# Moving the linear recurrence of a fused recurrence-and-experts kernel to earlier units, with its input rotations on VectorE

## The chip, the cores and the metric

The kernel runs on the 8 cores of one Trainium2 chip. Each core computes 512 of the 4096 tokens, with all weights, and the cores don't talk to each other. The metric is the device time in microseconds of the slowest core.

## What is computed

The input x has 16 sequences of 256 tokens with 128 features. After a layer norm, two branches are added to x. One is a diagonal complex recurrence over time (a linear recurrent unit) with an input matrix B, an output matrix C and a skip term; the other a mixture of 64 experts (8 chosen for each token, each expert 88 wide) with two shared experts.

```python
x = L0_attn_inputs
xn = _layernorm(x, axis=-1)
x = x + _L0_attn_ref(xn, ...) + _L0_ffn_ref(xn, ...)
# recurrence
diag_lambda = jnp.exp(-nu + 1j * theta)
Bu = jnp.einsum('hd,btd->bth', B_norm, inputs_c)
h = diag_lambda * h + bu_t
out = jnp.einsum('bth,dh->btd', hs, C_complex).real + inputs * D_skip
# experts
expert_out = jax.vmap(lambda gw_, uw_, dw_: _mlp(x, gw_, uw_, dw_))(Wg, Wu, Wd)
routed = jnp.einsum('eth,te->th', expert_out, rw)
shared = _mlp(x, Sg, Su, Sd)
out = (routed + shared).reshape(B, S, H)
```

## The kernel before

Features lie on the partitions, the core's 512 tokens in the free dimension. The experts' hidden rows are dealt out into 46 *units* of 128 rows (two of the shared experts, then 11 groups of four units), so one unit holds some rows of every expert. A unit u has a gate product and an up product (each 128x128 weights by 128x512 tokens), a Silu of the gate, the up product times the tokens' expert weights (`up`), their product (`product`, the unit's hidden tile `hid`), and a down product that is summed up in the PSUM bank p_y over all units.

All products are close to full float32: weights and tokens are split into a high and a low part in float32r, and `three_passes` (L976 to L981) does high by high, low by high and high by low. The downs of the units 0 to 9 and 42 to 45 are plain float32 products instead (L1035), which needs no split of `hid`. Where `hid` is split, ScalarE writes the high part (`hi`, L646) and the low part comes from GpSimd (`lo`, L525) or, for the units in `DVE_LO` (even units from `FOUR_GATES` on), from VectorE (`unit_lo`, L894); the units of `DVE_LO` keep their product in the gate's PSUM bank until then.

Each engine's instructions stand in an order that is written out by hand, unit by unit, with small tables that say behind which unit a further step stands. Engines meet through semaphores alone. TensorE does gate and up of unit u, then the down of unit u - 7 to u - 4 (`DOWN_TRAIL`; five behind for most units). A gate waits until its bank is free (`wait_bank_free`): until the product of the unit that had the bank before is done, or its low part for units of `DVE_LO`. Gates rotate over three banks up to unit `FOUR_GATES` - 1, over four from there on, the fourth being p_s (`GATE_BANK`, L186); ups rotate over three.

The weights of groups 4 to 9 come by transfers that GpSimd issues: the first (`high_part`, L487) brings a rounded copy, ScalarE negates it (`negate`, L622), and the second (`low_part`, L492) adds the weights to that, which leaves the low part. They stand in GpSimd's queue between its low parts; group i's gate waits for the second.

The recurrence h = lambda h + Bu is made real by turning the input backward in time, scanning with the decay |lambda| alone, and turning the states forward. Its steps lie between those of the units:

- ScalarE: the angles (`angle`, `turns`, `whole_turns`), the sine and cosine tables (`sine`, `cosine`, `drive_tables`), the copy of the two input products out of p_s (`drive_out`), the decay table, the high parts of the states.
- TensorE: `drive` computes the imaginary and then the real part of B x into p_s, behind the downs in `DRIVE_BEHIND`; the second waits until the first has been copied. `join`, near the end, multiplies the states by C.
- GpSimd: the clamp of the angles, four input and four output rotations (products with the tables, L539), the low parts of the states.
- VectorE: two angle steps (L903), the sums of the rotated parts (`rotated`, L911), four scans (L919: two parts, two sequences), and `carry` (L924), which adds the skip term to x.

The tables that place them are `between` on GpSimd (L581), and one `recurrence` each on ScalarE (L702) and VectorE (L927).

Of the kernel before, what the change touches and what calls it, by code (L numbers as in the profile page):

```python
# [46 lines left out]
ROTATE = ["re_cos", "im_sin", "im_cos", "re_sin", "out_re_cos", "out_im_sin", "out_re_sin", "out_im_cos"]  # L47
ROTATE_SUM = ["in_re", "in_im", "h_re", "h_im"]
# [7 lines left out]
def build(nc, x_tok, x_feat, small, shared_down, lru_mats, routed, out):  # L56
# [34 lines left out]
    with ctx:  # L91
# [70 lines left out]
        def part(k):  # L162
# [22 lines left out]
        FOUR_GATES = 16  # L185
        GATE_BANK = [u % BANKS if u < FOUR_GATES else (1, 2, 0, 2 * BANKS)[u % 4] for u in range(U)]  # L186
# [28 lines left out]
        rates_step, angle_step, rotate_step, rotate_sum = (  # L215
            sem(s) for s in ("rates_step", "angle_step", "rotate_step", "rotate_sum"))

        drive_ready, drive_moved, tables_ready, decay_ready, scan_ready = (
            sem(s) for s in ("drive_ready", "drive_moved", "tables_ready", "decay_ready", "scan_ready"))
# [213 lines left out]
        def _(pool):  # L433
# [94 lines left out]
            def clamp():  # L528

                after(pool, angle_step, ANGLE, "less_b")  # L530
                pool.tensor_scalar(angles[:, 2, :], angles[:, 2, :], 3.1415925, -3.1415925, ALU.min,
                                   ALU.max).then_inc(angle_step, 1)

            def rotation(name, out_, a, b):

                k = ROTATE.index(name)
                if k:
                    pool.wait_ge(rotate_step, k)
# [3 lines left out]
            def re_cos():  # L542
                pool.wait_ge(drive_moved, 2)
                pool.wait_ge(tables_ready, 1)
                rotation("re_cos", A, RE, gcos_t)

            def im_sin():
                rotation("im_sin", B, IM, gnsin_t)

            def im_cos():  # L550
                rotation("im_cos", C, IM, gcos_t)

            def re_sin():
                rotation("re_sin", S, RE, gnsin_t)
# [14 lines left out]

            def state_lo(k):  # L570
# [26 lines left out]
        def _(act):  # L597
# [27 lines left out]
            def drive_out(k):  # L625

                act.wait_ge(drive_ready, k + 1)
                act.copy((IM, RE)[k], p_s[:, :]).then_inc(drive_moved, 1)

# [38 lines left out]
            def angle():  # L668

                after(act, rates_step, RATES, "powers")  # L670
# [12 lines left out]
            def decay_table():  # L683
                act.activation(decay[:, :], time_t[:, :], ACT.Identity, scale=0.0, bias=col(DECAY)).then_inc(
                    decay_ready, 1)
# [25 lines left out]
            for u in range(U):  # L711
# [6 lines left out]
                if u in DRIVE_OUT_SLOTS:  # L718
                    drive_out(DRIVE_OUT_SLOTS.index(u))
# [10 lines left out]
        def _(dve):  # L730
# [174 lines left out]
            def rotated(name):  # L905

                a, b, op, last = {"in_re": (A, B, ALU.subtract, "im_sin"), "in_im": (C, S, ALU.add, "re_sin"),
# [266 lines left out]
```

## Time and profile before

| what | value |
|---|---|
| two runs | 118.30 and 123.91 us, median 121.11 us |
| the profiled execution | 118.02 us |
| its span on the slowest core | 116.2 us (114.9 to 116.2 us over the cores) |
| TensorE matmuls busy | 111.7 us, 96% of the span |
| VectorE busy | 88.7 us, 76% |
| ScalarE busy | 69.7 us, 60% |
| GpSimd busy | 75.8 us, 65% |

The span runs from the first to the last instruction of one core. Busy time is an average over a head (norm, routing, first weights), the loop over the units, and a tail, so an engine with 76% can still be full in one stretch. In the rows, PE is TensorE, DVE VectorE, ACT ScalarE, POOL GpSimd; a row's duration overlaps the next one's start a little, so the step from start to start is the cost in a queue. Matmul records have a modelled end: their starts are what to go by.

### The profile page before, as it was taken

How to read it: one execution, taken by the hardware profiler on the slowest of the kernel's cores; microseconds unless marked ns; L12 is line 12 of the kernel's file. 1: busy time of each engine (PE TensorE's matmuls, PEld its weight loads, DVE VectorE, ACT ScalarE, POOL GpSimd, SP SyncE). 2: the span in 40 equal slices, each digit the busy share in tenths (PEclk: the TensorE clock that was granted, in tenths of full speed). 3: DMA queues.
4: the chain of work that ended last, by engine and by line, in shares of the span. 5: the costliest groups of instructions: out<-in, count | busy, mean ns of one | idle time of the engine just before them, and what ended most of it. 6: DMA issues, size and time to landing. Idle time of an engine off the chain costs nothing.

```text
span 116.2 us, 1499 instructions; the slowest of 8 cores (114.9 to 116.2 us)
## 1 busy us (share of the span) xinstructions
PE 111.7 (96%) x451; PEld 82.8 (71%) x451; DVE 88.7 (76%) x177; ACT 69.7 (60%) x122; POOL 75.8 (65%) x82
## 2 busy tenths in 40 slices
PE   5999999999999999999999999989999999999990
PEld 2377788366566688887878788757878888887760
DVE  0789993998442467875986999999899799998431
ACT  4059998254338599599787685495646853843000
POOL 4427899979393197996879883419648789752000
PEclk9999988888899999999999999999999999999999
DMA  2999970004478784996998999846900000000002
GB/s 82 157 338 283 331 264 35 0 0 120 156 254 288 101 169 99 205 186 128 237 207 235 205 173 218 195 92 91 185 0 0 0 0 0 0 0 0 0 0 90
DMA packets 3895, 14.89 MB, mean 128 GB/s; under 512 B 432, under 2 KB 1200, under 8 KB 3888
## 3 DMA queue, kind: packets, MB, share of 16 engines
q0 software_dynamic: 1728, 9.44, 37.2%
q1 hardware_dynamic: 2160, 5.37, 15.7%
q8 instruction: 3, 0.05, 0.2%
q14 instruction: 4, 0.03, 0.1%
HBM read 14.54 MB, written 0.26 MB: 127 GB/s over the span
## 4 chain that ended last, share of the span: by engine, by line
PE 62%; DVE 10%; DMA 7%; ACT 6%; POOL 6%; issue 5%; DVEq 0%; POOLq 0%
PE p_y L1035 10%; DMA w_hi<-routed 7%; PE p_g L979 6%; PE p_u L981 5%; PE p_u L979 5%; PE p_u L980 5%; PE p_g L981 5%; PE p_g L980 5%; POOL hid_lo L525 4%; PE p_y L959 3%; DVE up_w L785 3%; PE p_y L980 3%; PE p_y L979 3%; PE p_y L981 3%; ACT hid_hi L646 2%
## 5 line engine op out<-in xcount | busy, mean ns | idle before, releaser
L785 DVE TENSOR_TENSOR up_w<-p_u,weight_T 128x512 f32<-128x512 f32 x41 | 28.0, 683 | 11.3 <-PE p_u L981 9.2
L634 ACT ACTIVATE p_g<-p_g 128x512 f32<-128x512 f32 x34 | 19.9, 586 | 26.0 <-PE p_g L981 26.0
L525 POOL TENSOR_TENSOR hid_lo<-hid,hid_hi 128x512 fp32r<-128x512 f32 x19 | 25.4, 1370 | 12.5 <-ACT hid_hi L646 12.5
L979 PE MATMUL p_g<-x_hi,w_hi 128*128 128x512 f32 x36 | 16.9, 470 | 0.5 <-DVE hid_lo L894 0.5
L979 PE MATMUL p_u<-x_hi,w_hi 128*128 128x512 f32 x43 | 17.4, 404 | 0.0
L981 PE MATMUL p_u<-x_lo,w_hi 128*128 128x512 f32 x43 | 17.3, 402 | 0.0
L980 PE MATMUL p_u<-x_hi,w_lo 128*128 128x512 f32 x43 | 17.2, 401 | 0.0
L480 POOL TENSOR_TENSOR w_lo<-raw_w,w_hi 128x512 fp32r<-128x512 f32 x11 | 14.5, 1329 | 1.1 <-ACT w_hi L604 1.0
L800 DVE TENSOR_TENSOR hid<-p_g,up_w 128x512 f32<-128x512 f32 x20 | 13.8, 689 | 1.1 <-PE p_y L1035 0.6
L981 PE MATMUL p_g<-x_lo,w_hi 128*128 128x512 f32 x36 | 14.5, 402 | 0.0
L980 PE MATMUL p_g<-x_hi,w_lo 128*128 128x512 f32 x36 | 14.4, 399 | 0.0
L980 PE MATMUL p_y<-hid_hi,w_lo 128*128 128x512 f32 x32 | 12.7, 397 | 0.0
L979 PE MATMUL p_y<-hid_hi,w_hi 128*128 128x512 f32 x32 | 12.6, 394 | 0.0
L981 PE MATMUL p_y<-hid_lo,w_hi 128*128 128x512 f32 x32 | 12.5, 392 | 0.0
L894 DVE TENSOR_TENSOR hid_lo<-p_g,hid_hi 128x512 fp32r<-128x512 f32 x13 | 8.9, 684 | 4.7 <-ACT hid_hi L646 4.7
L646 ACT CAST hid_hi<-hid 128x512 fp32r<-128x512 f32 x19 | 11.5, 610 | 0.0
L1035 PE MATMUL p_y<-hid,raw_w 128*128 128x512 f32 x20 | 10.7, 627 | 0.0
L979 PEld LDWEIGHTS p_g<-x_hi,w_hi 128*128 128x128 f32 x36 | 6.9, 192 | 4.8 <-issue 1.3
L981 PEld LDWEIGHTS p_u<-x_lo,w_hi 128*128 128x128 f32 x43 | 8.3, 193 | 2.0
L980 PEld LDWEIGHTS p_u<-x_hi,w_lo 128*128 128x128 f32 x43 | 8.3, 192 | 1.9
L979 PEld LDWEIGHTS p_u<-x_hi,w_hi 128*128 128x128 f32 x43 | 8.2, 191 | 1.9
L492 POOL DMA_DIRECT2D w_lo<-routed x6 | 5.7, 942 | 5.9 <-ACT w_lo L622 5.9
(179 smaller groups left out, 212.3 us busy)
## 6 DMA issues: line engine op xcount, KB each, us to landing
w_hi<-routed POOLq DMA_DIRECT2D x6, 768.0 KB, 6.5
w_lo<-routed POOLq DMA_DIRECT2D x6, 768.0 KB, 8.2
raw_w<-routed SPq DMA_DIRECT2D x4, 768.0 KB, 9.3
raw_w<-routed SPq DMA_DIRECT2D x3, 256.0 KB, 5.3
x_in<-x_tok SPq DMA_DIRECT2D x2, 128.0 KB, 2.6
raw_lru<-lru_mats SPq DMA_DIRECT2D x1, 256.0 KB, 8.3
x_res<-x_feat SPq DMA_DIRECT2D x1, 256.0 KB, 12.3
y_feat<-early_up SPq DMA_DIRECT2D x2, 128.0 KB, 1.9
```

The lines of the kernel that those rows point to most:

```text
L480: pool.tensor_tensor(block_part(b, 1), raw_block(b), block_part(b, 0).bitcast(F32), ALU.subtract).then_inc(w_lo_ready, 1)
L492: pool.dma_start(group_parts(i, 1), group_source(i), accum_op=ALU.add).then_inc(low_summed[i], 16)
L525: pool.tensor_tensor(hid_parts[1][:, u % RING, :], hid[:, u % RING, :], hid_parts[0][:, u % RING, :].bitcast(F32), ALU.subtract).then_inc( ...
L634: act.activation(early_silus[u][0:rows(u), :] if u < EARLY else gate, gate, ACT.Silu).then_inc(silu_ready, 1)
L646: act.copy(hid_parts[0][:, u % RING, :], hid_place(u)).then_inc(hi_ready, 1)
L785: dve.tensor_tensor(up_w[:, u % UP_RING, :], banks[UP_BANK[u]][:, :], weight_T[:, :], ALU.mult).then_inc(up_ready, 1)
L800: dve.tensor_tensor(hid_place(u), banks[GATE_BANK[u]][:, :], up_w[:, u % UP_RING, :], ALU.mult).then_inc(hid_ready, 1)
L894: dve.tensor_tensor(hid_parts[1][:, u % RING, :], hid_place(u), hid_parts[0][:, u % RING, :].bitcast(F32), ALU.subtract).then_inc(lo_dve, 1)
L979: pe.matmul(out_, w_hi, m_hi, start=start, stop=False)
L980: pe.matmul(out_, w_lo, m_hi, start=False, stop=False)
L981: return pe.matmul(out_, w_hi, m_lo, start=False, stop=stop)
L1035: pe.matmul(p_y[:, :], full_down(u), hid_place(u), start=first, stop=last).then_inc(y_done, 1)
```

## The change

Eight things change. The angle steps, tables, rotations, sums, scans and states move to the units 8 to 33 (11 to 41 before). The input products are no longer copied out of p_s by ScalarE: VectorE multiplies them by the tables straight out of PSUM (`rotate_in`), the last of the four in place, and subtracts in place (`input_sum`); the scans of the real part read p_s. The clamp goes from GpSimd to VectorE. Three sums (`in_im`, `h_re`, `h_im`) go from VectorE to GpSimd. The two drives stand behind downs 8 and 10 in place of 6 and 8, and the second waits for VectorE's second rotation. The first gate in p_s waits for the two scans that read it. Four gate banks, and VectorE's low parts, begin at unit 20 in place of 16, with the banks in another rotation, so the low parts of 16 and 18 go to GpSimd. The carry goes from unit 41 to 12.

```diff
-        FOUR_GATES = 16
-        GATE_BANK = [u % BANKS if u < FOUR_GATES else (1, 2, 0, 2 * BANKS)[u % 4] for u in range(U)]
+        FOUR_GATES = 20
+        GATE_BANK = [u % BANKS if u < FOUR_GATES else (2, 0, 1, 2 * BANKS)[u % 4] for u in range(U)]
...
                 if banks[bank] is p_s:
-                    eng.wait_ge(drive_moved, 2)
+                    eng.wait_ge(scan_ready, NSEQ)
...
+            def rotated(name):
+
+                a, b, op, last = {"in_im": (C, S, ALU.add, "re_sin"), "h_re": (A, B, ALU.add, "out_im_sin"),
+                                  "h_im": (C, S, ALU.subtract, "out_im_cos")}[name]
+                after(pool, rotate_step, ROTATE, last)
+                pool.tensor_tensor(a, a, b, op).then_inc(rotate_sum, 1)
...
-            between = {9: gamma, 15: clamp, 18: re_cos, 20: im_sin, 22: im_cos, 23: re_sin,
-                       29: out_re_cos, 31: out_im_sin, 33: out_re_sin, 35: out_im_cos, 37: state_lo_re,
-                       40: state_lo_im}
+            between = {9: gamma, 16: in_im, 20: out_re_cos, 22: out_im_sin, 24: h_re, 25: out_re_sin, 26: out_im_cos, 28: h_im,
+                       29: state_lo_re, 33: state_lo_im}
...
-            recurrence = {6: weight_out, 11: angle, 13: turns, 14: whole_turns, 23: decay_table, 18: sine, 19: cosine,
-                          20: drive_tables, 38: state_hi_re, 41: state_hi_im}
-            DRIVE_OUT_SLOTS = [11, 13]
+            def sine_tables():
+                sine()
+                cosine()
+                drive_tables()
+
+            recurrence = {6: weight_out, 8: angle, 9: turns, 10: whole_turns, 12: sine_tables, 15: decay_table,
+                          29: state_hi_re, 33: state_hi_im}
...
+            def clamp():
+
+                after(dve, angle_step, ANGLE, "less_b")
+                dve.tensor_scalar(less, less, 3.1415925, -3.1415925, ALU.min, ALU.max).then_inc(angle_step, 1)
+
+            def rotate_in(name, out_, table):
+
+                if name == "im_sin":
+                    dve.wait_ge(tables_ready, 1)
+                dve.wait_ge(drive_ready, 1 if name in ("im_sin", "im_cos") else 2)
+                dve.tensor_tensor(by_time(out_), by_time(p_s[:, :]), each_sequence(table), ALU.mult).then_inc(
+                    rotate_step, 1)
+
+            def input_sum():
+
+                after(dve, rotate_step, ROTATE, "re_cos")
+                dve.tensor_tensor(p_s[:, :], p_s[:, :], B, ALU.subtract).then_inc(re_ready, 1)
 
             def scan(k, s):
 
 
-                after(dve, rotate_sum, ROTATE_SUM, "in_im")
+                if k == 0:
+                    dve.wait_ge(re_ready, 1)
+                else:
+                    after(dve, rotate_sum, ROTATE_SUM, "in_im")
                 dve.wait_ge(decay_ready, 1)
                 at = slice(s * SEQ, (s + 1) * SEQ)
-                dve.tensor_tensor_scan((RE, IM)[k][:, at], decay[:, :], (A, C)[k][:, at], 0.0,
+                dve.tensor_tensor_scan((RE, IM)[k][:, at], decay[:, :], (p_s, C)[k][:, at], 0.0,
                                        ALU.mult, ALU.add).then_inc(scan_ready, 1)
...
-            recurrence = {15: [(turned, "less_a")], 16: [(turned, "less_b")],
-                          24: [(rotated, "in_re")], 26: [(rotated, "in_im")],
-                          27: [(scan, 0, 0), (scan, 0, 1)], 28: [(scan, 1, 0)], 29: [(scan, 1, 1)],
-                          35: [(rotated, "h_re")], 39: [(rotated, "h_im")], 41: [(carry,)]}
+            recurrence = {11: [(turned, "less_a"), (turned, "less_b"), (clamp,)], 12: [(carry,)],
+                          13: [(rotate_in, "im_sin", B, gnsin_t), (rotate_in, "im_cos", C, gcos_t)],
+                          15: [(rotate_in, "re_sin", S, gnsin_t), (rotate_in, "re_cos", p_s[:, :], gcos_t)],
+                          16: [(input_sum,)], 17: [(scan, 0, 0)], 18: [(scan, 0, 1)],
+                          20: [(scan, 1, 0)], 21: [(scan, 1, 1)]}
...
-                    pe.wait_ge(drive_moved, 1)
+                    after(pe, rotate_step, ROTATE, "im_cos")
...
-            DRIVE_BEHIND = [6, 8]
+            DRIVE_BEHIND = [8, 10]
```

Before, TensorE's queue at the second drive (the rows into p_s; p_y is a down, here of unit 8, p_g the next gate, of unit 13):

```order
L1035 MATMUL p_y<-hid,raw_w 128x512 [waits hid_ready]
L979 MATMUL p_s<-x_hi,lru_w_hi 128x512 [waits drive_moved,lru_lo_ready]
L980 MATMUL p_s<-x_hi,lru_w_lo 128x512
L981 MATMUL p_s<-x_lo,lru_w_hi 128x512
L979 MATMUL p_g<-x_hi,w_hi 128x512 [waits hid_ready]
```

And of the change, where the down is that of unit 10, in three passes, and the gate that of unit 15:

```order
L983 MATMUL p_y<-hid_hi,w_hi 128x512 [waits lo_ready,w_lo_ready]
L984 MATMUL p_y<-hid_hi,w_lo 128x512
L985 MATMUL p_y<-hid_lo,w_hi 128x512
L983 MATMUL p_s<-x_hi,lru_w_hi 128x512 [waits rotate_step,lru_lo_ready]
L984 MATMUL p_s<-x_hi,lru_w_lo 128x512
L985 MATMUL p_s<-x_lo,lru_w_hi 128x512
L983 MATMUL p_g<-x_hi,w_hi 128x512 [waits hid_ready]
```

The drive stands two downs later, behind the first down that needs a low part, and waits for VectorE's rotations (rotate_step) in place of ScalarE's copy.

Before, VectorE's queue at the end of its scans, units 27 to 29 (up_w is the unit's weighted up product, hid or p_g its product, hid_lo a low part of the even unit before):

```order
L919 SCALAR_TENSOR_TENSOR lru<-decay,lru 128x256 x2
L800 TENSOR_TENSOR hid<-p_s,up_w 128x512
L894 TENSOR_TENSOR hid_lo<-p_g,hid_hi 128x512
L785 TENSOR_TENSOR up_w<-p_u,weight_T 128x512
L919 SCALAR_TENSOR_TENSOR lru<-decay,lru 128x256
L800 TENSOR_TENSOR p_g<-p_g,up_w 128x512
L785 TENSOR_TENSOR up_w<-p_u,weight_T 128x512
L919 SCALAR_TENSOR_TENSOR lru<-decay,lru 128x256
L800 TENSOR_TENSOR hid<-p_g,up_w 128x512
L894 TENSOR_TENSOR hid_lo<-p_g,hid_hi 128x512
```

Of the change, units 15 to 18, from the third rotation to the second scan:

```order
L905 TENSOR_TENSOR lru<-p_s,gnsin_t 128x512
L905 TENSOR_TENSOR p_s<-p_s,gcos_t 128x512
L790 TENSOR_TENSOR hid<-p_g,up_w 128x512
L775 TENSOR_TENSOR up_w<-p_u,weight_T 128x512
L911 TENSOR_TENSOR p_s<-p_s,lru 128x512
L790 TENSOR_TENSOR hid<-p_g,up_w 128x512
L775 TENSOR_TENSOR up_w<-p_u,weight_T 128x512
L922 SCALAR_TENSOR_TENSOR lru<-decay,p_s 128x256
L790 TENSOR_TENSOR hid<-p_g,up_w 128x512
L775 TENSOR_TENSOR up_w<-p_u,weight_T 128x512
L922 SCALAR_TENSOR_TENSOR lru<-decay,p_s 128x256
```

Rotations and scans stand where VectorE has no low parts to do, one or two to a unit, each between a unit's up product and its product.

GpSimd's queue from group 7's first transfer on, as the difference of the two (hid_lo is a low part, L487 and L492 are the transfers, lru<-lru alone a sum):

```order
-L531 TENSOR_SCALAR angles<-angles 128x256 [waits angle_step]
 L487 DMA w_hi<-routed 128x1536 [waits y_done]
+L525 TENSOR_TENSOR hid_lo<-hid,hid_hi 128x512 [waits hi_ready]
+L552 TENSOR_TENSOR lru<-lru 128x512 [waits rotate_step]
+L492 DMA w_lo<-routed 128x1536 [waits negated]
+L525 TENSOR_TENSOR hid_lo<-hid,hid_hi 128x512 [waits hi_ready] x3
+L487 DMA w_hi<-routed 128x1536 [waits y_done]
+L531 TENSOR_TENSOR lru<-lru,cos_t 128x512 [waits rotate_step,scan_ready]
```

Group 6's second transfer, which directly followed group 7's first, now stands behind a low part and a sum.

## Rows read from the trace of the kernel before

**Rows 1.** Cores: span and mean granted TensorE clock of core 0 and of die 1.

```profile
core 0: 116.2 us, clock 0.973
...
die 1 (median of its cores): 115.1 us, clock 0.986
```

**Rows 2.** Waits of TensorE: line, releaser, us in total, times, longest.

```profile
PE p_g L979 <- DVE hid_lo L894: 0.5, 1, 0.5
```

**Rows 3.** Windows: length, busy us (instructions) of PE, PEld, DVE, ACT, POOL, clock, DMA.

```profile
36.00:44.00 8.00, 8.00 (x33) 5.79 (x32) 4.15 (x6) 6.06 (x11) 4.67 (x4) 1.00 0.75 149
...
68.00:78.00 10.00, 9.73 (x42) 7.43 (x40) 10.00 (x15) 6.32 (x11) 3.60 (x4) 1.00 0.83 173
```

**Rows 4.** Timeline of TensorE: start us, us, operation [idle before <- releaser].

```profile
41.84 0.39 PE L979 MATMUL p_y<-hid_hi,w_hi 128*128 128x512 f32 x1
...
43.95 0.40 PE L979 MATMUL p_g<-x_hi,w_hi 128*128 128x512 f32 x1
...
46.05 0.40 PE L979 MATMUL p_g<-x_hi,w_hi 128*128 128x512 f32 x1
...
78.18 0.50 PE L979 MATMUL p_g<-x_hi,w_hi 128*128 128x512 f32 x1 [0.46 <-DVE hid_lo L894]
```

**Rows 5.** Timeline of VectorE, units 28 to 31: scan, product of 28, low part of 28.

```profile
73.67 1.50 DVE L919 TENSOR_TENSOR_SCAN lru<-decay,lru 128x256 f32<-128x256 f32 x1
75.09 0.67 DVE L800 TENSOR_TENSOR p_g<-p_g,up_w 128x512 f32<-128x512 f32 x1
...
77.45 0.67 DVE L894 TENSOR_TENSOR hid_lo<-p_g,hid_hi 128x512 fp32r<-128x512 f32 x1
```

**Rows 6.** Timeline of ScalarE: negation of group 4, Silu 12, high part 10, two tables.

```profile
35.03 1.49 ACT L622 ACTIVATE w_lo<-w_hi 128x1536 fp32r<-128x1536 f32 x1
...
36.82 0.58 ACT L634 ACTIVATE p_g<-p_g 128x512 f32<-128x512 f32 x1
...
39.57 0.61 ACT L646 CAST hid_hi<-hid 128x512 fp32r<-128x512 f32 x1
...
54.68 0.50 ACT L665 ACTIVATE gnsin_t<-nsin_t,cols 128x256 f32<-128x256 f32 x1
55.09 0.50 ACT L666 ACTIVATE gcos_t<-cos_t,cols 128x256 f32<-128x256 f32 x1
```

**Rows 7.** Timeline of GpSimd: low part 10, two transfers, low part 27.

```profile
40.27 1.29 POOL L525 TENSOR_TENSOR hid_lo<-hid,hid_hi 128x512 fp32r<-128x512 f32 x1 [2.50 <-ACT hid_hi L646]
...
51.28 0.83 POOL L487 DMA_DIRECT2D w_hi<-routed  x1
51.89 1.12 POOL L492 DMA_DIRECT2D w_lo<-routed  x1
...
73.33 1.29 POOL L525 TENSOR_TENSOR hid_lo<-hid,hid_hi 128x512 fp32r<-128x512 f32 x1 [2.50 <-ACT hid_hi L646]
```

**Rows 8.** Timeline of VectorE: the up products of units 13 and 15.

```profile
39.88 0.69 DVE L785 TENSOR_TENSOR up_w<-p_u,weight_T 128x512 f32<-128x512 f32 x1 [1.56 <-PE p_u L981]
...
44.24 0.69 DVE L785 TENSOR_TENSOR up_w<-p_u,weight_T 128x512 f32<-128x512 f32 x1 [0.69 <-PE p_u L981]
```

**Rows 9.** Tile p_s: ns min/median/max, first and last start, of the products.

```profile
L800 DVE TENSOR_TENSOR hid<-p_s,up_w x7: 659/691/692, 52.9 to 105.0; 128x512 f32<-128x512 f32 x7
```

**Rows 10.** Tile lru: the same columns, for sums, scans and two rotations.

```profile
L911 DVE TENSOR_TENSOR lru<-lru x4: 683/1164/1473, 64.2 to 95.4; 128x512 f32<-128x512 f32 x4
L919 DVE TENSOR_TENSOR_SCAN lru<-decay,lru x4: 659/1042/1502, 70.0 to 76.3; 128x256 f32<-128x256 f32 x4
...
L539 POOL TENSOR_TENSOR lru<-lru,nsin_t x2: 1296/1527/1758, 83.7 to 87.9; 128x512 f32<-128x512 f32 x2
```

**Rows 11.** DMA issues of the page: engine, operation, KB, us to landing.

```profile
x_res<-x_feat SPq DMA_DIRECT2D x1, 256.0 KB, 12.3
```

**Rows 12.** Line 492, second transfers of six groups; then that of 51 to 53 alone.

```profile
DMA to landing us min/median/max: 6.9/8.2/11.7
...
DMA to landing us min/median/max: 11.7/11.7/11.7
```

More of the change, by code:

```diff
@@ L46 @@
 RATES = ["rates", "exponents", "powers", "one_e2", "one_e2_eps", "gamma"]
-ROTATE = ["re_cos", "im_sin", "im_cos", "re_sin", "out_re_cos", "out_im_sin", "out_re_sin", "out_im_cos"]
-ROTATE_SUM = ["in_re", "in_im", "h_re", "h_im"]
+ROTATE = ["im_sin", "im_cos", "re_sin", "re_cos", "out_re_cos", "out_im_sin", "out_re_sin", "out_im_cos"]
+ROTATE_SUM = ["in_im", "h_re", "h_im"]
 def after(eng, semaphore, steps, name):
@@ L214, in build @@
         routed_step = sem("routed_step")
[L215 to L219, printed above, removed]
+        rates_step, angle_step, rotate_step, rotate_sum, re_ready = (
+            sem(s) for s in ("rates_step", "angle_step", "rotate_step", "rotate_sum", "re_ready"))
+        drive_ready, tables_ready, decay_ready, scan_ready = (
+            sem(s) for s in ("drive_ready", "tables_ready", "decay_ready", "scan_ready"))
         state_hi_ready, state_lo_ready = sem("state_hi_ready"), sem("state_lo_ready")
@@ L526, in lo @@
                                    hid_parts[0][:, u % RING, :].bitcast(F32), ALU.subtract).then_inc(lo_ready, 1)
[L528 to L532, printed above, removed]
             def rotation(name, out_, a, b):
-                k = ROTATE.index(name)
-                if k:
-                    pool.wait_ge(rotate_step, k)
+                pool.wait_ge(rotate_step, ROTATE.index(name))
                 pool.tensor_tensor(by_time(out_), by_time(a), each_sequence(b), ALU.mult).then_inc(rotate_step, 1)
[L542 to L554, printed above, removed]
             def out_re_cos():
@@ L568, in out_im_cos, with in_im, h_re, h_im @@
                 rotation("out_im_cos", S, IM, cos_t)
+            def rotated(name):
[3 more added lines that the diff above has]
+                pool.tensor_tensor(a, a, b, op).then_inc(rotate_sum, 1)
+            def in_im():
+                rotated("in_im")
+            def h_re():
+                rotated("h_re")
+            def h_im():
+                rotated("h_im")
             def state_lo(k):
@@ L623, in negate @@
                     negated, 1)
-            def drive_out(k):
-                act.wait_ge(drive_ready, k + 1)
-                act.copy((IM, RE)[k], p_s[:, :]).then_inc(drive_moved, 1)
             def silu(u):
@@ L668, in angle @@
             def angle():
-                after(act, rates_step, RATES, "powers")
+                after(act, rates_step, RATES, "exponents")
                 act.wait_ge(time_ready, 1)
@@ L683, in decay_table @@
             def decay_table():
+                after(act, rates_step, RATES, "powers")
                 act.activation(decay[:, :], time_t[:, :], ACT.Identity, scale=0.0, bias=col(DECAY)).then_inc(
@@ L903, in turned @@
                 dve.scalar_tensor_tensor(less, turns, first, other, ALU.mult, ALU.add).then_inc(angle_step, 1)
-            def rotated(name):
-                a, b, op, last = {"in_re": (A, B, ALU.subtract, "im_sin"), "in_im": (C, S, ALU.add, "re_sin"),
-                                  "h_re": (A, B, ALU.add, "out_im_sin"),
-                                  "h_im": (C, S, ALU.subtract, "out_im_cos")}[name]
-                after(dve, rotate_step, ROTATE, last)
-                dve.tensor_tensor(a, a, b, op).then_inc(rotate_sum, 1)
+            def clamp():
[10 more added lines that the diff above has]
+                dve.tensor_tensor(p_s[:, :], p_s[:, :], B, ALU.subtract).then_inc(re_ready, 1)
             def scan(k, s):
-                after(dve, rotate_sum, ROTATE_SUM, "in_im")
+                if k == 0:
+                    dve.wait_ge(re_ready, 1)
+                else:
+                    after(dve, rotate_sum, ROTATE_SUM, "in_im")
                 dve.wait_ge(decay_ready, 1)
                 at = slice(s * SEQ, (s + 1) * SEQ)
-                dve.tensor_tensor_scan((RE, IM)[k][:, at], decay[:, :], (A, C)[k][:, at], 0.0,
+                dve.tensor_tensor_scan((RE, IM)[k][:, at], decay[:, :], (p_s, C)[k][:, at], 0.0,
                                        ALU.mult, ALU.add).then_inc(scan_ready, 1)
@@ L1066, in join @@
                 pe.wait_ge(state_lo_ready, 2)
-                pe.wait_ge(drive_moved, 2)
                 wait_hid(pe, U - 3)
```

2 lines of the change are left out of this document (removed).

## The prediction

> **What bounds the kernel now.** I read the cores first, then TensorE's waits, then the windows, then the timelines of single engines around the places that the change touches. The slowest core spans 116.2 us [rows 1], and the profiled execution took 118.02 us, so 1.82 us lie outside the span. TensorE waited for another engine only once after its start: 0.46 us, for VectorE [rows 2]. In the window 36 to 44 it is busy 8.00 of 8.00 us, and in 68 to 78 9.73 of 10.00, the only stretch of the loop with a hole; there VectorE is busy all 10.00 [rows 3]. The reader is to see that the kernel runs at the pace of its matmul passes, and that no pass is added or removed. Of the whole recurrence only that hole stands on the path.
>
> The hole: TensorE's steady unit is nine passes, 2.10 us (gate of unit 16 at 43.95, of unit 17 at 46.05), so unit 32's gate was due at 43.95 + 16 x 2.10 = 77.55. It came at 78.18, its engine idle 0.46 us until hid_lo [rows 4]. That is unit 28's low part, which VectorE computes out of the gate bank that unit 32 needs. It began at 77.45 because the scans stand before it in VectorE's queue: one of 1.50 us put off unit 28's product to 75.09, and another scan stands between the two [rows 5].
>
> **The change part by part.** *TensorE.* Same passes; the two drives (three passes each, 3 x 2.10 / 9 = 0.70 us) move behind downs 8 and 10. Everything between the old and the new place comes 0.70 us earlier, and from unit 15 on the old times hold. Three waits have to be met there.
>
> First, down 10. It stood at 41.84 [rows 4], now 41.14. It needs unit 10's low part, which GpSimd began at 40.27, 0.70 after ScalarE began its high part at 39.57 [rows 6, 7]. ScalarE's unit 12 now issues five table instructions behind its Silu. The Silu moves from 36.82 to 36.12, ends its turn at about 36.62, and the five, two of 0.3 and three of 0.41 from start to start (the last pair is shown, 54.68 to 55.09 [rows 6]), end at 38.5. Unit 13's Silu and the high part behind it, which could begin at 39.57 - 0.70 = 38.9, therefore come at 38.5 and 39.0; the low part begins at 39.7 and is over 1.29 later, at 41.0. Cover 0.1 to 0.2 us. ScalarE's negation of group 4, ahead of it in the queue, lost the drive copy that held it until 35.03 [rows 6]; if its weights land only then, all this is 0.3 later and TensorE loses 0.1. I take 0, bounds 0 and 0.3.
>
> Second, drive 1 at 41.14 + 0.70 = 41.84 now waits for VectorE's second rotation. Unit 13's up product was at 39.88 [rows 8], now 39.18; the tables are there at 38.5. At 0.60 each the rotations start at 39.8 and 40.4 and end at 41.1: cover 0.7 us. Behind a late drive stands all of TensorE.
>
> Third, unit 23's gate takes the bank of the scan's input and waits for two scans: due at 58.65, scans over by 51.5 (below). Cover 7 us.
>
> *VectorE.* Added from unit 11 to 21: a clamp (half the columns of a product, under 0.7), four rotations and one sum out of PSUM, the carry, four scans. Gone: two low parts (16 and 18), three sums, the first of them replaced. The trace has no rotation on VectorE. The nearest row is the product out of the same bank, 0.69 us [rows 9]; the far bound is the longest sum of two SBUF operands, 1.47 us [rows 10]. I take the near one, since PSUM is read in both, and 0.60 from start to start. Could they come out below it? The shortest such row is 0.66, so no gain. A scan was 0.66 to 1.50 [rows 10]. The long one of rows 5 began while GpSimd was in a low part from 73.33 [rows 7]; the real part's scans now read PSUM, so I take 0.66 for these two and 1.4 for the two others.
>
> With these steps VectorE's queue runs: up product of unit 15 at 44.24 as before, two rotations, product over at 46.65; unit 16, with the sum, at 48.45; unit 17, with a scan, at 50.25; unit 18 at 52.05. Up to unit 19 there are now three gate banks, so unit u's product must be over before unit u + 3's gate: due at 48.15, 50.25, 52.35, 54.45. Cover 1.5, 1.8, 2.1, 2.4 us. Units 20 and 21 carry the long scans; unit 20's low part is over at 59.85, unit 24's gate due at 60.75. Cover 0.9, the least on VectorE. After that VectorE has only up, product and every second low part, 5 x 0.60 = 3.0 us in 4.2, and the hole of 77.55 has no cause left. The carry needs x_res, whose load stands ahead of every wait in SP's queue and landed 12.3 us after its issue [rows 11]; at unit 12 it lies in free time (VectorE is busy 4.15 of 8.00 us in 36 to 44 [rows 3]).
>
> *GpSimd.* Gone: the clamp, four input rotations. Added: three sums, two low parts. A low part is 1.29 [rows 7], which I take for both; the far bound is the longest rotation of the same shape, 1.76 [rows 10], 0.46 more for each sum. Everything moves to units 16 to 33, and its weight transfers stand in the same queue. Following it at 1.25 from start to start: down 13, over at 50.6, frees group 7's first transfer (0.6), then the low part of 16 at 51.2, the sum at 52.45, group 6's second transfer at 53.7, low parts of 17, 18, 19 over by 58.15. The downs that need them are due at 55.85 (unit 16) and then every 2.10, so cover is 2 to 4 us; later ones have 3 to 4. The sum is over at 53.7, the scan that now waits for it on VectorE starts at 54.65: cover 0.9, and behind that scan stand unit 20's product and 21's up product. The moved transfer: group 6 was issued at 51.89 and took 11.7 us to land, the longest of six [rows 7, 12]. Issued at 53.7 it lands at 65.4 if it takes as long, and unit 26's gate is due at 64.95: a loss of 0.45. The median is 8.2, which leaves 3.0. I take 0, bounds 0 and 0.5.
>
> *ScalarE.* Two drive copies go, the rest moves; its slots have idle time ahead of the Silus. 0.
>
> Sum: 118.02 - 0.46 + 0 = 117.56 us. The two runs shown have their median at 121.11, halfway between 118.30 and 123.91; I forecast an execution like the profiled one, 0.28 below the lower of them.
>
> Where a page speaks against the change: by the Trainium skill, Perfetto Trace Analysis, section Optimizing Scalar/DVE Operations, VectorE's overhead is about 60 ns on SBUF and about 125 ns on PSUM. Estimated from that page the five PSUM operations would cost 0.3 us more; the product out of p_s is 0.69, the shortest sum in SBUF 0.68 [rows 9, 10], so the trace does not bear it out, and covers of 0.7 and more would take it: the sum stays.
>
> **The rivals.** *Given back.* The hole closes, and the thin covers fail: 0.1 to 0.3 at down 10, up to 0.5 at unit 26. Then 117.56 + 0.45 = 118.0, as before. For it: 0.2 us is little, and group 6 is issued 1.8 us later. Against: its long landing began beside another transfer issued at 51.28 [rows 7], which is now three us ahead. A version of the same time: the change doesn't do what it says, and VectorE is late elsewhere by as much.
>
> *VectorE against three banks (slower).* Every one of the five PSUM operations at 1.47, every scan at 1.50. Each step of 0.60 becomes 1.40. Drive 1 then starts at 42.6, a loss of 0.8. Behind it units 15 to 18 miss their banks by 0.1, 0.5, 0.5 and 0.5, unit 20's low part by 0.7: 3.1 in all, 117.56 + 3.1 = 120.7. It decides from 0.7 us of loss ahead of drive 1, or 0.9 up to unit 21. For it: the 1.47 and 1.50 [rows 10], and a VectorE without a pause from unit 15 to 21. Against: none of the seven products out of p_s is over 0.69 [rows 9]. By the Trainium skill, SBUF — State Buffer, section Who interferes with whom, a VectorE instruction contends with GpSimd's reads only when it has two SBUF inputs. By that rule the five and the real part's scans stay short and nothing of the 3.1 is lost; the trace agrees so far, with 0.66 to 0.69 for the one kind and 0.66 to 1.50 for the other.
>
> *More than the hole.* TensorE is busy all the rest, so this is only the clock: the other die's cores ran at 0.986 and spanned 115.1 [rows 1]. That is no doing of the change.
>
> **How the numbers follow.** Forecast 0.55, given back 0.27, VectorE against three banks 0.13, less than the forecast by the clock 0.05. Predicted time 117.6. Its own range is 117.0 to 118.0: half of the 1.1 us between the dies below, the 0.45 above. The upper end takes in the slower rival's full price, 120.7. A change of under 2% is about what a measurement of this kernel cannot tell from none; that is 2.4 us here. Faster by more: 0.02, from the clock alone. Slower by more (over 120.4): a third of the slower rival, 0.04. Within: 0.94.
>
> **What would show it.** Right: TensorE's wait at unit 32 is gone; the rotations out of p_s are 0.66 to 0.70; drive 1 follows down 10 without idle time; the span is 115.7 to 115.8. Wrong: a TensorE wait for the rotation at drive 1, for hid between units 18 and 21, for low parts at down 10, or for group 6 at unit 26; rotations of over 1 us; a new wait of VectorE for GpSimd's sum at unit 20 that reaches TensorE. If the hole closes and the time does not move, the sum's first term is wrong.

## The result, and the profile after

The changed kernel took 118.83 us (median of 18 runs, 118.62 to 127.03), the kernel before 118.20 on the same chip (17 runs, 117.94 to 123.91). The ratio is 1.0056, 95% interval 1.0042 to 1.0070: 0.6 us slower, where 0.46 faster was forecast. The profiled execution took 118.87 us.

The cores of the changed kernel, to be laid beside [rows 1]:

```profile
core 1: 117.1 us, clock 0.973
...
die 1 (median of its cores): 115.9 us, clock 0.988
```

At the same clock as before the slowest core spans 0.9 us more, and die 1 0.8 more. So this is not the clock. TensorE's waits in the changed kernel (line, releaser, us in total, times, longest), against [rows 2]:

```profile
PE p_g L983 <- DVE hid_lo L884: 1.2, 1, 1.2
```

It reads almost as before, one wait in the loop for a low part of VectorE, but it is another place and another length. TensorE's timeline of the changed kernel (start us, us, operation, [idle before <- releaser]), against [rows 4]:

```profile
41.31 0.39 PE L983 MATMUL p_y<-hid_hi,w_hi 128*128 128x512 f32 x1
...
42.01 0.40 PE L983 MATMUL p_s<-x_hi,lru_w_hi 128*128 128x512 f32 x1
...
62.29 0.50 PE L983 MATMUL p_g<-x_hi,w_hi 128*128 128x512 f32 x1 [1.22 <-DVE hid_lo L884]
```

Down 10 at 41.31 and the drive behind it at 42.01 stand without a pause, and unit 32's gate waits for nothing now. The new wait of 1.22 us is at unit 24's gate. Minus 0.46 plus 1.22 makes 0.76; 0.63 was measured. VectorE's timeline of the changed kernel says where the 1.22 comes from:

```profile
39.95 0.68 DVE L905 TENSOR_TENSOR lru<-p_s,gnsin_t 128x512 f32<-128x512 f32 x1
...
45.61 0.69 DVE L905 TENSOR_TENSOR p_s<-p_s,gcos_t 128x512 f32<-128x512 f32 x1
...
49.20 0.68 DVE L922 TENSOR_TENSOR_SCAN lru<-decay,p_s 128x256 f32<-128x256 f32 x1
...
54.81 4.46 DVE L922 TENSOR_TENSOR_SCAN lru<-decay,lru 128x256 f32<-128x256 f32 x1
59.20 0.67 DVE L790 TENSOR_TENSOR p_g<-p_g,up_w 128x512 f32<-128x512 f32 x1
...
60.38 0.68 DVE L922 TENSOR_TENSOR_SCAN lru<-decay,lru 128x256 f32<-128x256 f32 x1
...
61.56 0.68 DVE L884 TENSOR_TENSOR hid_lo<-p_g,hid_hi 128x512 fp32r<-128x512 f32 x1
```

Four scans of one size: the two of the real part read PSUM (p_s) and take 0.68 us; the first of the imaginary part, at unit 20, takes 4.46; the second 0.68. What the long one runs beside is in GpSimd's timeline of the changed kernel:

```profile
52.73 1.30 POOL L552 TENSOR_TENSOR lru<-lru 128x512 f32<-128x512 f32 x1
53.97 0.91 POOL L492 DMA_DIRECT2D w_lo<-routed  x1
54.60 4.12 POOL L525 TENSOR_TENSOR hid_lo<-hid,hid_hi 128x512 fp32r<-128x512 f32 x3
59.27 0.59 POOL L487 DMA_DIRECT2D w_hi<-routed  x1 [0.55 <-PE p_y L985]
```

The three low parts of units 17 to 19 follow one another from 54.60 to 58.72; the scan ends at 59.27, 0.55 after them, which is nearly its own 0.68. GpSimd instructions that follow one another without a pause, as these do, are called GpSimd's row below. How such a stall looks in the chain of waits (start us, us, what):

```profile
54.81 1.45 DVE lru L922
...
56.50 2.69 issue
59.20 0.67 DVE p_g L790
...
61.63 0.61 DVE hid_lo L884
62.29 0.50 PE p_g L983
```

No releaser is named inside the scan: the chain puts 2.69 us down to "issue", time in which the engine waited for nothing that the profile shows. The instruction had been released and stood in its engine. An instruction that lasts far longer than its shape warrants, with "issue" beside it in the chain, is the sign to look for.

**How the experiments are read.** They ran on four other chips, where the cores of the kernel before had a mean clock of 0.996 to 1.00 in the executions compared, and all times are some 2 us lower; each is compared with the kernel before on its own chip. Beside the times I give the median of the eight core spans, taken over the executions of a run, as it scatters less than the slowest core: 114.1 for the kernel before on the first of these chips (GpSimd held, scans moved, longer row, and GpSimd held in the kernel before) and 114.3 on the second (the changed kernel, scans from PSUM, sum, rotation). Ratios and core spans leave out executions in which a core or a die lay far behind the others. On the other two chips every version was run once or a few times for its trace, and its time is only noted.

The changed kernel once more, on the second chip:

> The changed kernel itself, beside the others on their chip. Theory: first scan of the imaginary part 4.4 to 4.5 us, TensorE's wait at unit 24 of 1.2 us, ratio 1.004 to 1.007 as first measured; against the kernel with the scans at 22 and 23 it is 1.2 us longer. Rival (the long scan belongs to one chip): no wait, ratio 0.991 to 0.995.

Ratio 1.0060 [1.0042, 1.0077], median core span 114.95, 0.7 more than before; the scan took 4.42 us and TensorE waited 1.2. The result is not one chip's.

And the kernel before under the profile, on the third:

> The kernel before, for its trace on this chip. Theory: TensorE's wait at unit 32 is 0.4 to 0.5 us on every core, from a scan of 1.4 to 1.5 us at unit 28, and no other wait in the loop. Rival: there is a second wait on some core, which the first trace did not show and which the versions without the long scans also lose.

116.6 us in the one execution, with the 0.5 us of [rows 2] at unit 32 and no other wait in the loop.

### The profile page after: what moved, and what is told of

It is laid out like the page before. It is cut to its first block, busy times and chain, and to the rows that moved or that the text cites. A ratio compares the mean times of both kernels' runs of the same rounds, so it can differ in the third digit from the quotient of the medians.

```text
span 117.1 us, 1497 instructions; the slowest of 8 cores (115.4 to 117.1 us)
## 1 busy us (share of the span) xinstructions
PE 111.9 (96%) x451; PEld 82.9 (71%) x451; DVE 88.2 (75%) x177; ACT 69.2 (59%) x120; POOL 75.6 (65%) x82
## 4 chain that ended last, share of the span: by engine, by line
PE 89%; DVE 4%; issue 4%; DVEq 0%
PE p_y L1039 10%; PE p_u L985 8%; PE p_g L983 8%; PE p_u L983 8%; PE p_u L984 8%; PE p_g L985 8%; PE p_g L984 8%; PE p_y L984 6%; PE p_y L983 6%; PE p_y L985 6%; PE p_y L963 4%; PE p_s L985 2%; PE p_s L983 2%; PE p_s L984 2%; DVE lru L922 1%
## 5 line engine op out<-in xcount | busy, mean ns | idle before, releaser
L525 POOL TENSOR_TENSOR hid_lo<-hid,hid_hi 128x512 fp32r<-128x512 f32 x21 | 28.4, 1415 | 17.5 <-ACT hid_hi L633 17.5
L621 ACT ACTIVATE p_g<-p_g 128x512 f32<-128x512 f32 x35 | 20.5, 586 | 28.0 <-PE p_g L985 28.0
L983 PE MATMUL p_g<-x_hi,w_hi 128*128 128x512 f32 x37 | 17.4, 470 | 1.2 <-DVE hid_lo L884 1.2
L790 DVE TENSOR_TENSOR hid<-p_g,up_w 128x512 f32<-128x512 f32 x23 | 15.8, 686 | 1.0 <-PE p_y L1039 0.5
L884 DVE TENSOR_TENSOR hid_lo<-p_g,hid_hi 128x512 fp32r<-128x512 f32 x11 | 7.6, 689 | 7.5 <-ACT hid_hi L633 7.5
L633 ACT CAST hid_hi<-hid 128x512 fp32r<-128x512 f32 x21 | 12.8, 613 | 0.0
L984 PEld LDWEIGHTS p_g<-x_hi,w_lo 128*128 128x128 f32 x37 | 7.2, 193 | 2.6 <-issue 1.3
```

Of the source, the lines that this page charges most:

```text
L525: pool.tensor_tensor(hid_parts[1][:, u % RING, :], hid[:, u % RING, :], hid_parts[0][:, u % RING, :].bitcast(F32), ALU.subtract).then_inc( ...
L621: act.activation(early_silus[u][0:rows(u), :] if u < EARLY else gate, gate, ACT.Silu).then_inc(silu_ready, 1)
L633: act.copy(hid_parts[0][:, u % RING, :], hid_place(u)).then_inc(hi_ready, 1)
L790: dve.tensor_tensor(hid_place(u), banks[GATE_BANK[u]][:, :], up_w[:, u % UP_RING, :], ALU.mult).then_inc(hid_ready, 1)
L884: dve.tensor_tensor(hid_parts[1][:, u % RING, :], hid_place(u), hid_parts[0][:, u % RING, :].bitcast(F32), ALU.subtract).then_inc(lo_dve, 1)
L983: pe.matmul(out_, w_hi, m_hi, start=start, stop=False)
```

## The experiments

### Is it the long scan, and does GpSimd's row of low parts make it?

Two ways to part them. The first lets GpSimd wait for the scans:

```diff
             def lo(u):
                 wait_hi(pool, u)
+                if u in (18, 19):
+                    pool.wait_ge(scan_ready, u - 15)
```

> Theory (a VectorE instruction with two SBUF inputs waits until GpSimd pauses, not only for the one instruction that is under way): GpSimd now pauses for the scans after its low parts of units 17 and 18, so the first scan of the imaginary part falls from 4.46 us to 1.3 to 1.9, the second stays under 1.4, TensorE's wait of 1.2 us at unit 24 goes, time 117.6 us, ratio to the kernel before 0.995. Rival 1 (the scan is long for itself, because its operand was just written by GpSimd): it stays at 4.46, the low parts of 18 and 19 come later still, ratio 1.005 or more. Rival 2 (the weight transfer issued at 53.97 is what holds it): 4.46 as well, ratio 1.005.

Measured: 115.46 us, ratio 0.9920 [0.9890, 0.9949]; median core span 113.25, 0.85 less than before. TensorE waits nowhere in the loop. Its GpSimd timeline, then its VectorE timeline:

```profile
52.66 1.59 POOL L527 TENSOR_TENSOR hid_lo<-hid,hid_hi 128x512 fp32r<-128x512 f32 x1
54.95 1.30 POOL L527 TENSOR_TENSOR hid_lo<-hid,hid_hi 128x512 fp32r<-128x512 f32 x1 [0.70 <-DVE lru L924]
```

```profile
52.87 1.93 DVE L924 TENSOR_TENSOR_SCAN lru<-decay,lru 128x256 f32<-128x256 f32 x1
```

The scan ends at 54.80, 0.55 after the single low part beside it (54.25), as it ended 0.55 after three. What it took beyond its 0.68 is about what was left of GpSimd's row.

The second moves the scans two units down and leaves GpSimd alone:

```diff
-                          20: [(scan, 1, 0)], 21: [(scan, 1, 1)]}
+                          22: [(scan, 1, 0)], 23: [(scan, 1, 1)]}
```

> The two scans of the imaginary part stand at units 22 and 23 in place of 20 and 21, where GpSimd's three low parts are over and its queue waits for the scans. Theory: both scans 0.66 to 0.70, no wait of TensorE at unit 24 or later, 117.6 us, ratio 0.995. Rival 1: the first scan is 4.46 again, unit 22's product is late and TensorE waits at unit 25 or 26, ratio 1.005 or more. Rival 2: 0.7 as no transfer is being issued then, so it is not told from the theory here.

Measured: 115.32 us (115.28 to 115.69), ratio 0.9909 [0.9878, 0.9940]; median core span 113.35. Its GpSimd timeline still has the three low parts in one row, over at 56.46, and VectorE's has the scans behind that:

```profile
52.38 4.08 POOL L525 TENSOR_TENSOR hid_lo<-hid,hid_hi 128x512 fp32r<-128x512 f32 x3
```

```profile
57.71 0.68 DVE L922 TENSOR_TENSOR_SCAN lru<-decay,lru 128x256 f32<-128x256 f32 x1
```

Both are 0.68, and TensorE waits nowhere in the loop. This version, one line from the changed kernel, is 0.9% faster than the kernel before, and by the ratios on the two chips (0.991 and 1.006) 1.5% faster than the changed kernel: the gain stays, and the cost goes.

Then the dose: one GpSimd instruction more in that row, of the same shape, its result used by nobody.

```diff
                 wait_hi(pool, u)
+                if u == 18:
+                    pool.tensor_tensor(early_up[:, 3, :], hid[:, u % RING, :],
+                                       hid_parts[0][:, u % RING, :].bitcast(F32), ALU.subtract)
```

> The changed kernel with one more GpSimd instruction of the low part's shape behind the low part of unit 17, its result unused, so that GpSimd's row without a pause is 1.25 us longer. Theory: the first scan of the imaginary part grows from 4.46 to 5.7 us, TensorE's wait at unit 24 from 1.2 to 2.4, 120.1 us, ratio 1.016. Rivals 1 and 2: the scan stays at 4.46 and the ratio at 1.005 to 1.006.

Scan and wait came as expected. VectorE's timeline, then TensorE's:

```profile
53.04 5.69 DVE L925 TENSOR_TENSOR_SCAN lru<-decay,lru 128x256 f32<-128x256 f32 x1
```

```profile
61.74 0.64 PE L986 MATMUL p_g<-x_hi,w_hi 128*128 128x512 f32 x1 [2.44 <-DVE hid_lo L887]
```

The instruction costs 1.23 us of scan and 1.22 of TensorE's wait. The time did not come as expected: 120.31 us, ratio 1.0314 [1.0265, 1.0363], for an expected 1.016. That is another effect, the clock; it stands in the last section.

### Does the term of the forecast hold by itself?

In the kernel before, the hole at unit 32 was put down to the scan of 1.50 us of [rows 5]. Here GpSimd's low part 27, beside which that scan ran [rows 7], waits for the scan; nothing else is changed in the kernel before.

```diff
                 wait_hi(pool, u)
+                if u == 27:
+                    pool.wait_ge(scan_ready, 3)
```

> The kernel before, with GpSimd's low part of unit 27 held until the third scan is done. Theory: the scan of 1.50 us falls to 0.7, unit 28's low part starts 0.8 earlier, TensorE's 0.46 us at unit 32 go, ratio 0.996, which is what the prediction's first term says. Rival (the hole is worth nothing, as time lost there is made up later): the wait goes and the ratio is 1.000.

Measured: ratio 0.9917 [0.9882, 0.9952]; median core span 113.4, 0.7 less. VectorE's timeline:

```profile
71.72 0.68 DVE L921 TENSOR_TENSOR_SCAN lru<-decay,lru 128x256 f32<-128x256 f32 x1
```

The scan of 1.50 is one of 0.68, and the wait at unit 32 is gone. The forecast's one term held in sign; its size was 0.7 and not 0.46 us. The 0.46 is the idle time, which counts from the modelled end of the pass before. By the starts, unit 32's gate was due at 77.55 and came at 78.18 [rows 4], 0.63 late, and its second pass, at 78.52, lost another 0.1. The new wait at unit 24 reads too short in the same way (1.39 by the start of its gate, and 0.1 behind it), so the difference of the two stays 0.76. In the times of the slowest core this run gained 0.9 us, 0.2 more than in the median core: the slowest core lay 0.3 us above the median core on average, and 0.6 in the kernel before. Why is open.

### Which inputs, and which instructions?

The imaginary scans read p_s instead of the GpSimd sum's output, at the old place. The imaginary states are then computed from the real part's input.

```diff
-                    eng.wait_ge(scan_ready, NSEQ)
+                    eng.wait_ge(scan_ready, 2 * NSEQ)
...
-                dve.tensor_tensor_scan((RE, IM)[k][:, at], decay[:, :], (p_s, C)[k][:, at], 0.0,
+                dve.tensor_tensor_scan((RE, IM)[k][:, at], decay[:, :], p_s[:, at], 0.0,
```

> All four scans read p_s, so the imaginary states are computed from the real part's input; the place in the queue, the wait for GpSimd's sum, GpSimd's queue and the transfers stay. Theory: with one SBUF input the scans at units 20 and 21 take 0.66 to 0.70 beside GpSimd's low parts, TensorE's wait at unit 24 goes, ratio 0.991 to 0.995. Rival 2 (the transfer): the scan stays at 4.46 and the wait at 1.2.

Measured: ratio 0.9927 [0.9902, 0.9952], from two executions; no wait of TensorE for it. VectorE's timeline, then GpSimd's:

```profile
53.01 0.68 DVE L922 TENSOR_TENSOR_SCAN lru<-decay,p_s 128x256 f32<-128x256 f32 x1
```

```profile
52.18 0.90 POOL L492 DMA_DIRECT2D w_lo<-routed  x1
52.80 4.11 POOL L525 TENSOR_TENSOR hid_lo<-hid,hid_hi 128x512 fp32r<-128x512 f32 x3
```

With one input in PSUM the scan goes through beside the whole row. So neither the scan as such nor GpSimd's being busy does it; two inputs in SBUF are needed. The transfer issued ahead of the row does not do it either: it stood there in the first experiment too, where the scan with two SBUF inputs took 1.93. By the Trainium skill, SBUF — State Buffer, section Who interferes with whom, a VectorE instruction with two SBUF inputs contends with a GpSimd instruction that reads SBUF. The trace agrees, with 0.68 against 4.46 us.

Is it special to a scan? Scans at 22 and 23, and at unit 20 a sum of two SBUF buffers whose result nobody uses:

```diff
+            def probe():
+                after(dve, rotate_sum, ROTATE_SUM, "in_im")
+                dve.tensor_tensor(early_up[:, 3, :], C, S, ALU.add)
...
-                          20: [(scan, 1, 0)], 21: [(scan, 1, 1)]}
+                          20: [(probe,)], 22: [(scan, 1, 0)], 23: [(scan, 1, 1)]}
```

> The scans stand at units 22 and 23, and at unit 20, in the old place of the first, stands a sum of two SBUF tiles (128x512) whose result is unused. Theory: any VectorE instruction with two SBUF inputs waits until GpSimd pauses, so the sum takes 4.4 us and TensorE waits 0.5 to 1.2 us at unit 24. Rival (only a scan is kept out by a row of GpSimd instructions; a sum gets in between two of them, as the rows of 1.47 before suggest): 1.5 to 2.0 us, no wait.

118.01 us in its one execution. VectorE's timeline:

```profile
53.49 4.46 DVE L927 TENSOR_TENSOR early_up<-lru 128x512 f32<-128x512 f32 x1
```

A plain sum is held as long as the scan was, and TensorE waited 0.8 us for unit 20's low part. And the GpSimd instruction in the row? A rotation as the additional one in place of a low part, its result unused:

```diff
+                if u == 18:
+                    pool.tensor_tensor(by_time(early_up[:, 3, :]), by_time(hid[:, u % RING, :]),
+                                       each_sequence(cos_t), ALU.mult)
```

> The changed kernel with an extra GpSimd rotation (two SBUF inputs, one of them a table read twice, result unused) behind the low part of unit 17. Theory: GpSimd's row is 1.25 us longer whatever its kinds are, so the scan is 5.7 us as with the extra low part. Rival (a low part that follows a low part keeps VectorE out, another kind lets it in): the scan gets in ahead of the rotation, 1.5 to 2.0 us, the rotation's row is 0.5 us longer, and TensorE's wait goes.

120.35 us in its one execution. VectorE's timeline:

```profile
53.55 5.69 DVE L925 TENSOR_TENSOR_SCAN lru<-decay,lru 128x256 f32<-128x256 f32 x1
```

The scan is as long as with the low part more. Both are GpSimd instructions that read SBUF; which of the two stood there made no difference.

### When does VectorE get in?

A scan of 4.46 us stays out over three GpSimd instructions, though each begins a new one. First: does the transfer issued ahead of the row matter? Group 6's second transfer behind low part 19:

```diff
-        LOW_SLOT = {10: 4} | {GU * i - 7: i for i in SUMMED_GROUPS[1:]}
+        LOW_SLOT = {10: 4, 13: 5, 20: 6} | {GU * i - 7: i for i in SUMMED_GROUPS[3:]}
```

> Group 6's second transfer is issued behind the low parts of units 17 to 19 in place of ahead of them, so the three follow GpSimd's sum without an issue between; the transfer is then late for unit 26, and only the scan's length and the rows around it are looked at. Theory as it stands after the first runs (GpSimd keeps VectorE out as long as its instructions follow each other without a pause): the scan, which begins in the first of the three, takes 3.2 to 4.4 us. Rival (a row is closed to VectorE only behind a transfer issue, where its instructions overlap, with rows of 1.6 us; else VectorE gets in after the one that is under way, as in the kernel before at 87.04): 1.0 to 1.9 us, and one low part has a row of 1.7 to 1.8.

116.84 us. VectorE's timeline, then GpSimd's:

```profile
53.32 2.27 DVE L922 TENSOR_TENSOR_SCAN lru<-decay,lru 128x256 f32<-128x256 f32 x1
```

```profile
52.50 2.54 POOL L525 TENSOR_TENSOR hid_lo<-hid,hid_hi 128x512 fp32r<-128x512 f32 x2
55.19 1.50 POOL L525 TENSOR_TENSOR hid_lo<-hid,hid_hi 128x512 fp32r<-128x512 f32 x1 [0.16 <-ACT hid_hi L633]
```

Neither side of the expectation had 2.27. Without the transfer GpSimd reached low part 19 before its input was ready and paused for 0.16 us. The scan stayed out over the boundary between the first two, and came in at that pause: it ends at 55.59, 0.55 after the two are over. So this boundary between two instructions let nothing in, and a pause of 0.16 us did. (The transfer then came too late: TensorE waited 0.7 us for it at unit 26, the loss that the forecast had as a bound.)

Then the row as in the changed kernel, but begun behind a pause, with the scan behind unit 20's product so that it starts inside:

```diff
+                if u == 17:
+                    pool.wait_ge(up_ready, 20 - EARLY + 1)
...
-                          20: [(scan, 1, 0)], 21: [(scan, 1, 1)]}
+                          21: [(scan, 1, 1)]}
...
                     product(u)
+                if u == 20:
+                    scan(1, 0)
```

> GpSimd waits ahead of the low part of unit 17 for unit 20's up product, so its row of three begins after a pause, and the first scan of the imaginary part, moved behind unit 20's product, arrives in the first of the three. Theory (kept out until GpSimd pauses): the scan takes 3.5 to 3.9 us. Rival (VectorE gets in once, behind the first instruction that follows a pause, as in the kernel before at 87.04 where the row behind was 1.76): 1.0 to 1.4 us, and the second low part has a row of 1.7 to 1.8.

115.84 us. VectorE's timeline (the first and the second scan), then GpSimd's:

```profile
54.02 1.35 DVE L924 TENSOR_TENSOR_SCAN lru<-decay,lru 128x256 f32<-128x256 f32 x1
...
55.87 1.13 DVE L924 TENSOR_TENSOR_SCAN lru<-decay,lru 128x256 f32<-128x256 f32 x1
```

```profile
53.53 4.57 POOL L527 TENSOR_TENSOR hid_lo<-hid,hid_hi 128x512 fp32r<-128x512 f32 x3 [0.17 <-DVE up_w L777]
```

The theory of that run, that only the end of the row lets VectorE in, fell. The first scan came in behind the first of the three: that low part was over at 54.81, the scan at 55.37, 0.56 later. The second scan came in behind the second low part, over at 56.46: it was done at 57.00, while the row ran on to 58.10. So the rival, that VectorE gets in once, fell short too. GpSimd paid for both: its first low part lasted 1.28 us, the second 1.67 and the third 1.69. The same without the pause, the first scan in the same place:

> The same without the pause ahead of the low part of unit 17, the scan behind unit 20's product: both the theory and the rival have the scan kept out, 3.5 to 3.9 us.

128.60 us, with cores 4 and 5 at a granted clock of 0.83, so only the trace of a core at 1.00 is read. VectorE's timeline of core 1, then GpSimd's:

```profile
53.06 3.72 DVE L922 TENSOR_TENSOR_SCAN lru<-decay,lru 128x256 f32<-128x256 f32 x1
```

```profile
52.12 4.10 POOL L525 TENSOR_TENSOR hid_lo<-hid,hid_hi 128x512 fp32r<-128x512 f32 x3
```

Out to the end of the row, 56.22, and done 0.56 later. The pause ahead of the row made the difference between 1.35 and 3.72.

## Why the prediction was wrong

**The step that failed** is the price of the imaginary part's scans: "0.66 for these two and 1.4 for the two others". The first of the two others measured 4.46 us, the second 0.68. The place was the one named as the thinnest on VectorE, unit 20's low part with a cover of 0.9 us ahead of unit 24's gate. By the forecast's steps that low part was over at 59.85; it was over at 62.24, and unit 24's gate, due at 60.75 by the forecast and at 58.80 + 2.10 = 60.90 by the start of unit 23's, came at 62.29. The 2.39 us between 59.85 and 62.24, from start to start: the scan started 0.16 late, held the queue 4.39 and not 1.4 (2.99 more), and the second scan 0.59 and not 1.4 (0.81 less); the steps behind it make the last 0.05. The size of the first term, the hole, was off as well, 0.7 for 0.46, but the other way: by it alone the gain would have been larger.

**Why 1.4 was taken, and why its bound was no bound.** The longest times of [rows 10], 1.47 and 1.50, were read as what such an instruction costs beside GpSimd. They were the rest of one GpSimd instruction plus the instruction's own time: the scan of [rows 5] began at 73.67 beside a low part from 73.33 to 74.62 that stood alone, after 2.50 us of idle [rows 7], and ended at 75.17, 0.55 after it. The sums of 1.47 did meet two GpSimd instructions in a row, but the row had begun behind a pause. GpSimd's timeline of the kernel before, then VectorE's:

```profile
86.67 1.30 POOL L525 TENSOR_TENSOR hid_lo<-hid,hid_hi 128x512 fp32r<-128x512 f32 x1 [1.66 <-ACT hid_hi L646]
87.92 1.76 POOL L539 TENSOR_TENSOR lru<-lru,nsin_t 128x512 f32<-128x512 f32 x1
```

```profile
87.04 1.47 DVE L911 TENSOR_TENSOR lru<-lru 128x512 f32<-128x512 f32 x1
```

The sum came in behind the first, over at 87.97: it was done at 88.51, 0.54 later. The rotation behind it lasted 1.76 us, 0.46 more than the same one at 83.72 (1.30), which is the 1.76 that the forecast took as the far bound of GpSimd's price. The other sum of 1.47, at 95.44, and the carry of 1.62, at 100.19, show the same. So the longest times of the kernel before held no more than one GpSimd instruction each. The forecast itself had the new row: low parts of units 17, 18 and 19 without a pause, over by 58.15, and the scan beside them from 54.65. With what the runs showed (over 0.55 after the row) the sum was to be had: scan over at 58.7, then product, up product, second scan, product and low part, started 0.59 apart, over at 61.7, 0.9 us after the gate was due, and a time of 117.56 + 0.9 = 118.5. Measured: 118.83.

**What held.** The hole at unit 32 stood on the path: it went in the changed kernel, and its removal alone made the kernel before faster. Rotations and sum out of PSUM took 0.68 to 0.69 us, not 1.47, and the real part's scans 0.68. The five tables behind ScalarE's unit 12 cost nothing, for down 10 followed its up pass without a pause, and so did drive 1 down 10. Unit 23's gate, the carry, and group 6's transfer, issued at 53.97 where 53.7 was reckoned, made no wait.

**The rivals.** "Given back" was right that the gain would go, and wrong in both its places: neither down 10 nor unit 26 waited. "VectorE against three banks" had the place and the engine right, VectorE up to unit 21 with 0.9 us of cover, and a wrong cause: none of the PSUM instructions was long, and the loss came from one instruction of which it had the price at 1.50. "More than the hole" did not come. The rule quoted in the second of these rivals agreed with the times of all these instructions (its "only" leaves out VectorE's two-port modes, which the section names beside it); it was used there to clear the PSUM instructions, and not turned on the two scans that it speaks against. The forecast also held that a change of under 2% cannot be told from none; the interval measured was 0.3% wide.

**What is open.** What decides whether VectorE comes in at a boundary between two GpSimd instructions. Wherever it did, it had first come beside an instruction that began behind a pause of GpSimd (0.40 to 1.66 us in the kernel before, 0.17 in the experiment). Whether it also comes in when it first meets such a row further on was not tried.

## What to carry to other kernels

A VectorE instruction with two inputs in SBUF can cost, beside GpSimd, the time to the end of GpSimd's row and not only of its current instruction: before such an instruction is moved, list what GpSimd has back to back at that time, above all where the same change gives GpSimd more work. Take one input from PSUM, move it behind the row, or put a short wait into GpSimd's queue. And a longest row of a trace bounds a price only for the neighbours that the trace had; with other neighbours it has to be worked out from the mechanism.

## What the runs showed of the hardware that was not expected

**A row shuts VectorE out.** The scan of 0.68 us took 1.93 beside one GpSimd instruction, 4.46 beside three, 5.69 beside four, each time over 0.54 to 0.56 us after the row. A pause of 0.16 us inside a row let it in (2.27), and where a pause of 0.17 stood ahead of the row it came in behind the first (1.35), and the second scan behind the second (1.13). By the Trainium skill, SBUF — State Buffer, section SBUF: two separate sides, whichever of the two starts first gets the shared port pair for its whole instruction, and the other is blocked. The traces agree for the times of 1.35 and 1.13 and for the sums and the carry in the kernel before; where the row followed GpSimd's earlier work directly, GpSimd's next instruction went ahead of the waiting VectorE twice and three times more.

**A pause that the clock fell after.** In the run with a low part more in the row TensorE stood idle for 2.42 to 2.46 us on every core. The windows of core 3 there (us; busy us and instructions of PE, PEld, DVE, ACT, POOL; granted clock; DMA share, GB/s):

```profile
60.00:61.00 1.00, 0.00 (x0) 0.00 (x0) 1.00 (x2) 1.00 (x1) 0.40 (x1) 1.00 0.70 123
...
62.00:63.00 1.00, 1.00 (x3) 0.74 (x3) 0.96 (x3) 0.34 (x1) 1.00 (x2) 0.50 0.85 326
...
64.00:65.00 1.00, 1.00 (x4) 0.81 (x3) 0.94 (x3) 0.36 (x1) 1.00 (x2) 0.50 0.47 74
65.00:66.00 1.00, 1.00 (x5) 0.77 (x5) 0.97 (x3) 0.00 (x0) 0.25 (x1) 0.82 1.09 197
```

After the pause the granted clock is 0.50, the level of 1.2 GHz, for some three us, and a pass takes 0.43 us from start to start instead of 0.235. Seven of the eight cores show a mean clock of 0.985 or 0.986 and spans of 117.3 to 118.1 us; core 7, with the same wait and a clock of 1.00, spans 116.3. So 1.0 to 1.8 us come on top of the wait, which is about what the ratio of 1.031 has over the 1.016. With the rotation in the row the wait was as long, and four of the eight cores had a mean clock of 0.984 to 0.986. What sets these cores apart is open. In the changed kernel the wait of 1.22 us left the clock at 1.00 in every window from 60 to 66. A wait twice as long cost more than twice as much.
